# Input transposes of six batches moved from TensorE to VectorE's 32x32 block transpose and sixteen SBUF-to-SBUF DMAs

## The edit

For batches 2 to 7 the eight TensorE transposes of `xn1` are gone. VectorE turns every 32x32 block of `xn1` in one instruction into `turned`; sixteen DMAs of SyncE place the blocks in `xT_raw` (feature chunks on the partitions, tokens in the order (q, j, r)); ScalarE and VectorE read `xT_raw` with a reordering access pattern in place of the PSUM bank and write `xT_hi` and `xT_lo`. The turns of the banks are renumbered, and TensorE waits for `x_lo_ready` ahead of the z products. Batches 0 and 1, and all transposes of `xn2`, stay as they were.

```diff
--- before.py
+++ after.py
@@ -36,9 +36,6 @@
 
 
 ZT, UV, SC, YA, XT, X2T = range(6)
-A_USES = 12
-
-
 FIRST_TURNS = {(0, XT): 0, (0, ZT): 2, (0, UV): 4, (1, XT): 6, (0, SC): 8, (1, ZT): 10, (0, YA): 12, (1, UV): 14,
                (0, X2T): 16}
 FIRST_HIGHS = {(0, XT): 0, (0, ZT): 2, (0, UV): 4, (1, XT): 6, (1, ZT): 8, (1, UV): 10, (0, X2T): 12}
@@ -48,22 +45,14 @@
 
     if isinstance(b, int) and (b, stage) in FIRST_TURNS:
         return FIRST_TURNS[b, stage]
-    if stage == XT:
-        return b * A_USES - 2
-    if stage == X2T:
-        return b * A_USES + (10 if isinstance(b, int) and b == last else 12)
-    return b * A_USES + 2 + 2 * stage
+    return b * 10 + {ZT: 4, UV: 6, SC: 8, YA: 10, X2T: 12}[stage]
 
 
 def highs_of(b, stage, last):
 
     if isinstance(b, int) and (b, stage) in FIRST_HIGHS:
         return FIRST_HIGHS[b, stage]
-    if stage == XT:
-        return b * 8 - 2
-    if stage == X2T:
-        return b * 8 + (6 if isinstance(b, int) and b == last else 8)
-    return b * 8 + 2 + 2 * stage
+    return b * 6 + {ZT: 4, UV: 6, X2T: 8}[stage]
 
 
 def build(nc, x, w_attn, w_o, w1, w2, w3, out):
@@ -122,6 +111,8 @@
         veps1, veps2 = sb("veps1", [P, NB]), sb("veps2", [P, NB])
         rstd1, rstd2 = sb("rstd1", [P, NB]), sb("rstd2", [P, NB])
         xn1, xn2 = sb("xn1", [P, NB, D]), sb("xn2", [P, NB, D])
+        turned = sb("turned", [P, NB * D])
+        xT_raw = sb("xT_raw", [P, KD, T])
         xT_hi, xT_lo = sb("xT_hi", [P, KD, T], F32R), sb("xT_lo", [P, KD, T], F32R)
         x2T_hi, x2T_lo = sb("x2T_hi", [P, KD, T], F32R), sb("x2T_lo", [P, KD, T], F32R)
         z_hi, z_lo = sb("z_hi", [P, KD, T], F32R), sb("z_lo", [P, KD, T], F32R)
@@ -166,6 +157,8 @@
         hid_hi_ready, hid_lo_ready, hid_lo_last = sem("hid_hi_ready"), sem("hid_lo_ready"), sem("hid_lo_last")
         d_full, out_ready = sem("d_full"), sem("out_ready")
         stored = sem("stored")
+        turned_ready, xT_landed = sem("turned_ready"), sem("xT_landed")
+        x_hi_ready, x_lo_ready = sem("x_hi_ready"), sem("x_lo_ready")
         waits_alone = sem("waits_alone")
 
         block = ctx.enter_context(nc.Block())
@@ -239,12 +232,30 @@
                 dst = xs[:, bass.ds(i * XB, XB)].rearrange("p (j d) -> p j d", j=NB)
                 src = x_dram[:, bass.ds(i, 1)].rearrange("p o j d -> p (o j) d")
                 sp.dma_start(dst, src).then_inc(x_loaded, 16)
-            with sp.Fori(0, B - 1) as i:
-
-                sp.wait_ge(out_ready, 2 * i + 2)
-                dst = out_dram[:, bass.ds(i, 1)].rearrange("p o j d -> p (o j) d")
-                src = xs[:, bass.ds(i * XB, XB)].rearrange("p (j d) -> p j d", j=NB)
+
+            def store(b):
+                sp.wait_ge(out_ready, 2 * b + 2)
+                dst = out_dram[:, bass.ds(b, 1)].rearrange("p o j d -> p (o j) d")
+                src = xs[:, bass.ds(b * XB, XB)].rearrange("p (j d) -> p j d", j=NB)
                 sp.dma_start(dst, src).then_inc(stored, 16)
+
+            def place(b):
+
+                sp.wait_ge(turned_ready, b - 1)
+                if not isinstance(b, int):
+
+                    sp.wait_ge(x_lo_ready, (b - 2) * KD)
+                for q in range(4):
+                    src = turned[32 * q:32 * q + 32, :].rearrange("c (k m e) -> c k m e", k=KD, e=P)
+                    for m in range(4):
+                        sp.dma_start(xT_raw[32 * m:32 * m + 32, :, q * P:(q + 1) * P], src[:, :, m, :]).then_inc(xT_landed, 16)
+
+            place(2)
+            store(0)
+            with sp.Fori(2, B - 1) as i:
+                place(i + 1)
+                store(i - 1)
+            store(B - 2)
 
             for h in range(2):
                 sp.wait_ge(out_ready, 2 * B - 1 + h)
@@ -298,8 +309,11 @@
             def z_products(b):
 
                 x_hi, x_lo = xT_of(b)
+                if not (isinstance(b, int) and b < 2):
+
+                    pe.wait_ge(x_lo_ready, (b - 1) * KD)
                 for m in range(KD):
-                    bk = a_take(b, ZT, m, need=XT)
+                    bk = a_take(b, ZT, m, need=XT if isinstance(b, int) and b < 2 else None)
                     ms = slice(m * P, (m + 1) * P)
                     three(bk[:, :], [(m_hi[:, k, ms], m_lo[:, k, ms], x_hi[:, k, :], x_lo[:, k, :])
                                      for k in range(KD)]).then_inc(a_full, 1)
@@ -482,8 +496,6 @@
                     pe.wait_ge(prep_drained, N_FILLS)
                 down(f, 0)
                 up(f, 5)
-                if ahead:
-                    turn(a + 1, XT, xn1, xn1_ready)
                 down(f, 1)
                 down(f, 2)
                 down(f, 3)
@@ -524,6 +536,14 @@
 
             def x_high(b):
                 high_pair(b, XT, lambda k: xT_of(b)[0][:, k, :])
+
+            def x_high_landed(b):
+
+                act.wait_ge(xT_landed, (b - 1) * 256)
+                for k in range(KD):
+                    act.activation(xT_hi[:, k, :].rearrange("p (j q r) -> p j q r", j=NB, q=4),
+                                   xT_raw[:, k, :].rearrange("p (q j r) -> p j q r", j=NB, q=4), ACT.Copy)\
+                       .then_inc(x_hi_ready, 1)
 
             def z_high(b):
                 high_pair(b, ZT, lambda m: z_hi[:, m, :])
@@ -642,7 +662,7 @@
                     hid_high(f, n)
                 gates(f, 5)
                 if ahead:
-                    x_high(a + 1)
+                    x_high_landed(a + 1)
                 hid_high(f, 5)
                 tail_stack(f)
                 x2_high(a)
@@ -689,6 +709,24 @@
             def x_low(b):
                 for k in range(KD):
                     low(b, XT, k, xT_of(b)[0][:, k, :], xT_of(b)[1][:, k, :])
+
+            def turn_blocks(b):
+
+                wait_alone(dve, xn1_ready, (b + 1) * NB)
+                if not isinstance(b, int):
+
+                    dve.wait_ge(xT_landed, (b - 2) * 256)
+                dve.transpose(turned[:, :].rearrange("p (g j r) -> p g j r", j=NB, r=32),
+                              xn1[:, :, :].rearrange("p j (g c) -> p g j c", c=32)).then_inc(turned_ready, 1)
+
+            def x_low_landed(b):
+
+                for k in range(KD):
+                    dve.wait_ge(x_hi_ready, (b - 2) * KD + k + 1)
+                    dve.tensor_tensor(xT_lo[:, k, :].rearrange("p (j q r) -> p j q r", j=NB, q=4),
+                                      xT_raw[:, k, :].rearrange("p (q j r) -> p j q r", j=NB, q=4),
+                                      xT_hi[:, k, :].rearrange("p (j q r) -> p j q r", j=NB, q=4).bitcast(F32),
+                                      ALU.subtract).then_inc(x_lo_ready, 1)
 
             def z_low(b, chunks=range(KD)):
                 for m in chunks:
@@ -819,6 +857,7 @@
                 hidden(f, 1)
                 if ahead:
                     normalise(a + 1, mv1, rstd1, rstd1_ready, a + 3, xn1, xn1_ready)
+                    turn_blocks(a + 1)
                 hidden(f, 2)
                 mask(a, 0)
                 mask(a, 1)
@@ -829,7 +868,7 @@
                 hidden(f, 5)
                 normalise(a, mv2, rstd2, rstd2_ready, a * 2 + 2, xn2, xn2_ready, (2, 3))
                 if ahead:
-                    x_low(a + 1)
+                    x_low_landed(a + 1)
                 x2_low(a)
                 add_ffn(f)
```

## The program it belongs to

```python
def attn(x, w_attn, w_o):                 # x: (8, 512, 256), W = 128
    q, k, v = jnp.split(x @ w_attn.T, 3, axis=-1)
    q = q / W                             # then in blocks of W tokens; a block sees itself and the one before
    sim = jnp.einsum('bwie,bwje->bwij', bq, bk2)
    sim = jnp.where(keep[None], sim, 0.0)
    out = jnp.einsum('bwij,bwje->bwie', jnp.square(jax.nn.relu(sim)), bv2)
    return out.reshape(Bn, Tn, Dn) @ w_o.T

def ffn(x, w1, w2, w3):                   # h = 704; weights quantised to -1, 0, 1
    hidden = jax.nn.sigmoid(_bitlinear(x, w1)) * _bitlinear(x, w2)
    return _bitlinear(hidden, w3)

x = x + attn(_layernorm(x), w_attn, w_o)
x = x + ffn(_layernorm(x), w1, w2, w3)
```

## Baseline

| | before |
|---|---|
| time, median of 3 (lowest to highest) | 251.09 us (250.84 to 252.65) |
| span of the profiled execution | 249.0 us |
| mean granted TensorE clock | 1.000 |
| PE busy | 241.9 us (97%), 1594 matmuls |
| DVE busy | 169.3 us (68%) |
| ACT busy | 126.8 us (51%) |
| POOL busy | 117.1 us (47%) |
| DMA | 11,307 packets, 11.75 MB |
| a DVE pass over 128x512 f32 (L687, x2T_lo) | 690 ns, mean of 16 |
| chain that ended last | PE 89%, DVE 4%, DMA 2% |

### One profiled run, no edit

The page is one execution under the profiler, slowest core; times in us unless marked ns, Lnnn a source line. Parts: engine busy times, 40 slices in busy tenths (PEclk is TensorE's granted clock), DMA queues, the critical chain, the costliest instruction groups (busy, mean ns, idle before and its releaser), DMA issues.

```text
span 249.0 us, 4807 instructions
## 1 busy us (share of the span) xinstructions
PE 241.9 (97%) x1594; PEld 217.8 (87%) x1594; DVE 169.3 (68%) x376; ACT 126.8 (51%) x226; POOL 117.1 (47%) x132
## 2 busy tenths in 40 slices
PE   7899989999999999999999999999999999999994
PEld 6789877899888988899888988899888998899884
DVE  3689997677684966777684966767684974457353
ACT  2576476645437534645446534546356444644460
POOL 2622794673067704574067613475057622565250
PEclk9999999999999999999999999999999999999999
DMA  7963450000200010000200001000200002000202
GB/s 224 345 200 106 149 170 1 1 3 1 84 3 0 1 65 21 0 0 0 84 0 0 0 33 51 0 0 0 84 0 0 0 3 81 0 3 0 84 3 84
DMA packets 11307, 11.75 MB, mean 47 GB/s; under 512 B 416, under 2 KB 11040, under 8 KB 11296
## 3 DMA queue, kind: packets, MB, share of 16 engines
q1 hardware_dynamic: 10480, 10.81, 13.5%
q10 hardware_dynamic: 816, 0.79, 0.9%
HBM read 7.41 MB, written 4.19 MB: 47 GB/s over the span
## 4 chain that ended last, share of the span: by engine, by line
PE 89%; DVE 4%; DMA 2%; ACT 1%; issue 1%; POOL 1%; SPq 0%; POOLq 0%
PE up L364 33%; PE a_bank L294 33%; PE d_bank L387 16%; PE a_bank L285 4%; DMA wat<-in_L_attn_w_attn_dram 2%; PE d_bank L410 2%; DVE z_lo L687 1%; DVE above L778 1%; DVE below L778 1%; ACT x2T_hi L523 1%; POOL rstd L859 1%; DVE x2T_lo L687 1%; ACT w12T L576 0%; PE up L285 0%; PE d_bank L402 0%
## 5 line engine op out<-in xcount | busy, mean ns | idle before, releaser
L874 POOL TENSOR_TENSOR hid_lo<-hid,hid_hi 128x512 fp32r<-128x512 f32 x39 | 50.9, 1305 | 95.0 <-ACT hid_hi L562 95.0
L364 PE MATMUL up<-x2T_hi,w12T 128*128 128x512 f32 x176 | 69.7, 396 | 0.8 <-ACT w12T L576 0.6
L364 PE MATMUL up<-x2T_lo,w12T 128*128 128x512 f32 x176 | 69.6, 396 | 0.0
L739 DVE TENSOR_TENSOR hid<-up,gate 128x512 f32<-128x512 f32 (+1 forms) x48 | 33.0, 687 | 45.7 <-ACT gate L553 45.4
L562 ACT ACTIVATE hid_hi<-hid 128x512 fp32r<-128x512 f32 x40 | 25.2, 630 | 31.5 <-DVE hid L739 31.5
L387 PE MATMUL d_bank<-w3T,hid_hi 128*128 128x256 f32 x160 | 40.7, 291 | 0.0
L364 PEld LDWEIGHTS up<-x2T_hi,w12T 128*128 128x128 f32 x176 | 33.1, 188 | 8.0 <-ACT w12T L576 0.8
L364 PEld LDWEIGHTS up<-x2T_lo,w12T 128*128 128x128 f32 x176 | 33.0, 188 | 7.0
L387 PE MATMUL d_bank<-w3T,hid_lo 128*128 128x256 f32 x160 | 39.1, 281 | 0.0
L553 ACT ACTIVATE gate<-up 128x512 f32<-128x512 f32 x40 | 23.5, 587 | 19.7 <-PE up L364 19.6
L681 DVE TENSOR_SCALAR xn<-xs,mv,rstd 128x256 f32 (+1 forms) x64 | 29.2, 507 | 2.1 <-POOL rstd L859 1.3
(11 more groups left out here) (126 smaller groups left out, 513.9 us busy)
## 6 DMA issues: line engine op xcount, KB each, us to landing
xs<-in_L_attn_x_dram SPq DMA_DIRECT2D x7, 512.0 KB, 4.2
out_dram<-xs SPq DMA_DIRECT2D x7, 512.0 KB, 2.9
w_n<-in_L_ffn_w_dram SPq DMA_DIRECT2D x2, 640.0 KB, 5.9
w_n<-in_L_ffn_w_dram SPq DMA_DIRECT2D x1, 704.0 KB, 8.1
wat<-in_L_attn_w_attn_dram SPq DMA_DIRECT2D x1, 512.0 KB, 5.7
out_dram<-xs SPq DMA_DIRECT2D x2, 256.0 KB, 2.2
xs<-in_L_attn_x_dram ACTq DMA_DIRECT2D x1, 256.0 KB, 3.6
xs<-in_L_attn_x_dram SPq DMA_DIRECT2D x1, 256.0 KB, 3.2
```

What stands on the lines that cost most here:

```text
L364: last = pe.matmul(up_bank[n % 2][g][:, :], w12T[:, k, c, :], part[:, k, :], start=(at == 0), stop=(at == 2 * KD - 1))
L739: dve.tensor_tensor(hid[rows, n % 2, :], up_bank[n % 2][1 if n < HC else 0][rows, :], gate[rows, n % 2, :], ALU.mult).then_inc(hid_ready, 1)
L874: pool.tensor_tensor(o, i, h.bitcast(F32), ALU.subtract).then_inc(hid_lo_ready, 1)
```

## Forecast, written ahead of the run

TensorE, 97% busy, was taken to bound the kernel; 5.3 us come free, but two overlapping chains take it back. The longer, sixteen issues, adds 8 us: 259 us; predicted 258 us, range 249 to 268.

## On the chip

The edit cost 5.2% of the run time.

The kernel after takes 263.96 us (median of 4, 262.95 to 266.55) against 250.97 us for the kernel before, run beside it (250.54 to 252.65): a ratio of 1.052, 95% interval 1.0465 to 1.0575. It is slower by 13 us.

A forecast was written before the change was run, and what follows sets the result against it.

The forecast's parts named there:

- TensorE's gain of 5.3 us: In TensorE's stream: eight transposes fewer free 0.88 us a batch, 5.3 us over six batches.
- VectorE's longer order: VectorE, after the normalisation: an added pass of about 1.3 us against 0.9 us slack; alone 253 to 254 us.
- Sixteen issues: SyncE's queue: issues at 0.56 us plus 2 us landing delay ScalarE, then z, by 1.3 us a batch.
- The way to the other side: Copy issues cost 0.38 us or less, VectorE's pass fits 0.9 us slack: 246 us; chance of over 1% faster 0.13.

## Review

### Why the prediction was right, and where its steps were off

**The outcome and its main cause.** Slower was forecast at 258 us (249 to 268), and the kernel went from 250.97 to 263.96 us. The main cause is one serial chain that the change puts beside TensorE: VectorE's block transpose (1.25 us and a 0.23 us wait ahead of it), then sixteen DMA issues 0.64 us apart (10.2 us a batch), then the landing, then ScalarE, which works in order and had stood idle for 2.4 us waiting for it, then GpSimd's pass for the tail (the last 64 hidden features), for which TensorE stood 1.33 us a batch. Both links were taken away on the chip. With four issues that move the same bytes, and one operand of a VectorE pass in PSUM, the kernel took 253.99 us (a steady step of 28.76 us against 30.25 us): 10 us gone with the number of issues, once a side effect told of below is out of the way. With sixteen issues and no block transpose it took 255.62 us (a steady step of 28.75 us); that edit shortens both the chain and VectorE's own order.

**TensorE's gain of 5.3 us.** The forecast read it from two start times, 0.88 us a batch. It is real: with four issues, no block transpose, and one operand in PSUM, the steady step fell from 28.29 to 27.42 us and the span from 249.0 to 243.6 us, 5.4 us. In the kernel after it does not shorten the step, since TensorE waits for others.

**VectorE's longer order.** The forecast gave the pass 1.3 us, against a slack of 0.9 us ahead of the second layer norm's transposes, and 253 to 254 us (0.3 to 0.5 us a batch) if it were the only cost. The pass took 1.25 us plus the wait, so what follows came 1.47 us later: the hidden pass started 2.89 us after the one before it, and now 4.36 us. Before and after:

```profile
127.73 0.69 DVE L739 TENSOR_TENSOR hid<-up,gate 128x512 f32<-128x512 f32 x1 [0.92 <-ACT gate L553]
...
130.62 0.68 DVE L739 TENSOR_TENSOR hid<-up,gate 128x512 f32<-128x512 f32 x1
```

```profile
135.76 0.69 DVE L777 TENSOR_TENSOR hid<-up,gate 128x512 f32<-128x512 f32 x1 [0.92 <-ACT gate L573]
...
140.12 0.65 DVE L777 TENSOR_TENSOR hid<-up,gate 128x512 f32<-128x512 f32 x1
```

With that cost alone left the kernel took 253.99 us (beside it the kernel before took 252.42 us), and its steady step was 0.47 us longer than before. The size was right; the place was not quite. Against the 27.42 us step that is possible without it, the pass costs 1.34 us a batch, 7.8 us by the end of the work. The slack that ran out first was not the one at the second layer norm's transposes: TensorE stopped already in attention, for `at_lo` (the low part of the squared scores, made by GpSimd), and was 0.95 us late behind it; only the remaining 0.4 us came from the second layer norm's transposes on. VectorE was busy for two thirds of the time and yet had no room for 1.5 us at that place, because masks, squares and `at_lo` stand behind it in order.

**Sixteen issues.** The mechanism was right and the size short: a loss of 1.3 us a batch was forecast, and the later steps lost 1.9 to 2.0 us. The forecast took 0.56 us an issue, which is how long one issue lasts on the queue; the issues of the kernel after lasted 0.6 us but stood 0.64 us apart, so sixteen took 10.2 us in place of 9.0. In the kernel before, too, two loads of SyncE's queue that lasted 0.58 and 0.51 us started 0.62 us apart. Against that, the forecast added the 2 us of the landing behind the end of the last issue, where ScalarE started 1.3 us behind it. Counted from the start of the first layer norm's normalisation, ScalarE started at 15.4 us, and 14.8 were forecast. From there the z products, the first of the next batch, followed 3.8 us later (3.9 forecast), and by the path that was named: the tail's two ScalarE passes, the `x2` high parts, and VectorE's first `x2` low pass. What the forecast did not name is GpSimd's tail pass, which holds TensorE ahead of them and ends within 0.1 us of that path. With the first two steps below, the whole is 13 us where 8 were forecast.

**The first two steps.** Not foreseen. In the first step the sixteen issues took 11.1 us, TensorE stood 2.2 us for the tail, and after that idle stretch the granted clock fell; after the stops of 1.3 us in the later steps it did not. TensorE's wait between 55 and 70 us, and the windows of the kernel after (length, PE, PEld, DVE, ACT, POOL busy, PEclk, DMA share, GB/s):

```profile
PE d_bank L401 <- POOL tail_st L913: 2.2, 1, 2.2
```

```profile
61.00:64.50 3.50, 1.78 (x9) 1.49 (x10) 2.48 (x5) 1.97 (x4) 1.33 (x1) 0.96 0.01 2
64.50:69.50 5.00, 5.00 (x17) 3.96 (x16) 1.93 (x3) 1.20 (x2) 0.00 (x0) 0.69 0.31 105
69.50:74.50 5.00, 5.00 (x35) 4.59 (x34) 3.55 (x11) 2.31 (x4) 1.99 (x3) 1.00 0.00 0
```

In the middle window the clock is 0.69 of full speed, a mix of the levels 1.2 and 2.4 GHz, and 17 products passed, where the kernel before had 27 in the 5 us at the same place of its step. The first two `z_hi` passes of that step, in which ScalarE takes TensorE's results, stand 2.43 us apart, and 1.40 us in each later step:

```profile
65.53 0.60 ACT L535 ACTIVATE z_hi<-a_bank 128x512 fp32r<-128x512 f32 x1 [2.50 <-PE a_bank L305]
67.96 0.60 ACT L535 ACTIVATE z_hi<-a_bank 128x512 fp32r<-128x512 f32 x1 [1.83 <-PE a_bank L305]
```

That 1.03 us is what the second step lost beyond its successors (3.0 against 1.95 us). How much of the 3.1 us of the first the clock took is open. The four executions of this kernel differ in it: the one with a granted clock of 1.000 had a span of 260.6 us and took 262.98 us, the one with 0.985 had 264.5 us. By these four, about 2 us of the profiled execution's span, and 1 us of the median, go along with the clock.

**The way to the other side.** The forecast said that if the copies landed early and the VectorE pass fitted in its slack, 246 us would follow. That was incomplete. With four issues and no block transpose the kernel took 251.59 us, as long as before. The change has a third cost that the forecast missed: the low part of the input, `xT_lo`, used to be made from a PSUM bank and `xT_hi`, and now from two tensors in SBUF. Beside two such VectorE passes, 1.29 us together, GpSimd's tail pass took 2.34 us in place of 1.28 us, and TensorE waited for it. With the one operand put back in PSUM, everything else equal, the tail pass was 1.28 us again and the kernel took 245.55 us. By the end of the work (the start of the last VectorE pass) this operand is worth 5.5 us without the block transpose and 6.1 us with it. The Trainium skill, SBUF — State Buffer, section "Who interferes with whom", says that a VectorE instruction with two SBUF inputs contends with a GpSimd instruction that reads SBUF, because its second input comes over the read interface that the two share, and that this contention is an exclusive lock in which the order of issue decides who is blocked. The traces agree: the tail pass starts 0.08 us behind `xT_lo` and ends 1.06 us later than beside the PSUM form, nearly the 1.21 us that the two `xT_lo` passes still had to run.

**Why the parts do not add.** In the kernel after itself the third cost does not show: the copies land so late that `xT_lo` is all but done when the tail pass starts, which takes 1.33 us. Taking away twelve issues won only 4.5 us (263.96 to 259.48 us), as it moved `xT_lo` back beside the tail pass. One path from the kernel before to the kernel after, with the steady step and the span at each point:

| | steady step, us | span, us |
|---|---|---|
| the kernel before | 28.29 | 249.0 |
| eight transposes gone, four issues, no block transpose, one `xT_lo` operand in PSUM | 27.42 | 243.6 |
| that operand in SBUF | 28.36 | 249.1 |
| the block transpose added | 29.80 | 257.6 |
| sixteen issues: the kernel after | 30.25 | 262.9 |

The last line adds 5.3 us of span, of which 3.5 us fall in the first two steps, and only 0.45 us to a steady step, as the cost of the operand goes when that of the issues comes. Where the tail pass takes its 1.3 us on both sides, with four issues and the operand in PSUM against the kernel after, the steady step differs by 1.49 us (28.76 against 30.25). Sixteen issues with the operand in PSUM were not run.

### What to carry to other kernels

Price a chain of small DMAs on one queue by issues times the distance between their starts (0.64 us here, for 32 KB each), not their durations, plus one landing, and compare that with the moment at which the first in-order engine asks for it; what stands behind the wait on that engine is late too. Slack is a property of the place, not of the busy share: 1.5 us more on VectorE, busy for 68%, cost 7.8 us over six batches. When data move from PSUM to SBUF, look at each VectorE instruction that now has two SBUF operands, and at what GpSimd does beside it.

### What the runs showed of the hardware that was not expected

- VectorE's block transpose of 128x1024 f32 took 1.25 us with its strided read pattern, as long as two 128x512 f32 passes with one PSUM operand (1.25 to 1.28 us).
- Sixteen SBUF-to-SBUF DMAs of 32 KB, issued back to back from SyncE, stood 0.64 us apart (median 0.597 us on the queue, 1.39 us at most); each landed 1.9 us after its issue (1.8 to 2.8 us).
- A GpSimd pass over 64x512 f32 grew from 1.28 to 2.34 us beside two VectorE passes with two SBUF operands each, and was untouched (1.28 us) by the same passes with one operand in PSUM.
- After TensorE had stood 2.2 us, its granted clock was 0.69 in a window of 5 us behind it (64.5 to 69.5 us); after stops of 1.3 to 1.4 us in the later steps it stayed at 1.00.
- ScalarE read 128x512 f32 from SBUF in a reordering pattern in 0.62 us, against 0.60 us from PSUM for the passes of the same size.
